# First attention: two heads of a pair in different 64-row halves of TensorE's array

### What does this kernel compute?

```python
q = (x @ Wq.T + bq).reshape(b, n, H, HD)
k = (x @ Wk.T + bk).reshape(b, n, H, HD)
v = (x @ Wv.T + bv).reshape(b, n, H, HD)
score = jnp.einsum('bihd,bjhd->bhij', q, k)
attn = jax.nn.softmax(score / SQRT_D, axis=-1)
o = jnp.einsum('bhij,bjhd->bihd', attn, v).reshape(b, n, f)
```

### What does the change do?

The heads of a pair move to rows 0 and 64 of both tiles. A max product contracts 48 rows and a score product 51, in place of 96 and 99. The zeroing of `QZ` goes, and `QZ` loses its head axis. Each of the three rows of a group's maxima is loaded once per half, in six transfers instead of three.

```diff
+HALF = 64
-                    row = hp * KROWS
+                    row = hp * HALF
...
-                                eng.dma_start(QZ[row:row + D, p, :, hp, :], src[hp, k * D:(k + 1) * D].rearrange("r (x t) -> r x t", t=T)
+                                eng.dma_start(QZ[row:row + D, p, :, :], src[hp, k * D:(k + 1) * D].rearrange("r (x t) -> r x t", t=T)
...
-                        zero(QZ[:, 1].rearrange("p a s t -> p (a s t)"), s_frame)
...
-                        nc.gpsimd.memset(QZ[:, 0, :, :, :], 0.0).then_inc(s_frame, 1)
...
-                                row = 2 * KROWS + m
-                                sp.dma_start(QZ[row:row + 1, p, 2 * g:2 * g + 2, :, :].rearrange("p a h (b t) -> p (a h b) t", t=P),
-                                             mrow[:, xp, m, :]).then_inc(s_mrow[xp], 16)
+                                for hp in range(2):
+                                    row = hp * HALF + KROWS + m
+                                    sp.dma_start(QZ[row:row + 1, p, 2 * g:2 * g + 2, :].rearrange("p a (b t) -> p (a b) t", t=P),
+                                                 mrow[hp * 8:hp * 8 + 8, xp, m, :]).then_inc(s_mrow[xp], 16)
...
-                                col = (u // 2) * 8 + (i % 2) * 4 + 2 * (u % 2) + i // 2
+                                col = (i % 2) * 8 + (u // 2) * 4 + 2 * (u % 2) + i // 2
...
-                            return QZ[0:rows, p, slot, hp, :], KS[0:rows, p, slot, :]
+                            at = slice(hp * HALF, hp * HALF + rows)
+                            return QZ[at, p, slot, :], KS[at, p, slot, :]
...
-                                q, kk = heads(p ^ over, hp, 2 * g2 + pl, 2 * KROWS)
+                                q, kk = heads(p ^ over, hp, 2 * g2 + pl, KROWS)
...
-                                q, k = heads(p, j % 2, 2 * g + j // 2, 2 * KROWS + MROWS)
+                                q, k = heads(p, j % 2, 2 * g + j // 2, KROWS + MROWS)
```

More of the change, by code:

```diff
@@ L209, in prep @@
                 s_w, s_x, s_hn, s_one = sem("weights_loaded"), [sem("first_x_loaded"), sem("x_loaded")], sem("half_neg_set"), sem("ones_set")
-                s_frame, s_vframe = sem("frames_set"), sem("value_frame_zero")
+                s_frame, s_vframe, s_vset = sem("frames_set"), sem("value_frame_zero"), sem("value_frame_set")
                 s_st, s_sm, s_var, s_ps = sem("stats_ready"), sem("small_step"), sem("var_ready"), sem("pool_step")
@@ L236, in step @@
                                 sp.wait_ge(s_scr[0], WRITES)
-                                sp.wait_ge(s_frame, 3)
+                                sp.wait_ge(s_frame, 1)
                                 load_qk(sp, QZ, KS, s_qk, 0, 0, (0, 1))
@@ L281, in _ @@
                         nc.scalar.mul(VA[:, :, :, 17:18].rearrange("p a b c -> p a (b c)"),
-                                      unit_col[:, :].unsqueeze(2).to_broadcast([P, 2, TT * H]), 1.0).then_inc(s_frame, 1)
+                                      unit_col[:, :].unsqueeze(2).to_broadcast([P, 2, TT * H]), 1.0).then_inc(s_vset, 1)
                     @block.gpsimd
@@ L478, in attention @@
                 s_wet, s_wes, s_wsc = s("router_transposed"), s("router_in_sbuf"), s("router_written")
-                QK_LOADS, M_LOADS = 16 * 18, 16 * MROWS
+                QK_LOADS, M_LOADS = 16 * 18, 16 * 2 * MROWS
                 SM, AVB, MISC = 3, 5, 7
@@ L1527, in build @@
                 lg = sb("lg", [P, NT, E], FP32, v_stack)
-                QZ = sb("QZ", [P, 2, 8, 2, T], BF16, v_stack)
+                QZ = sb("QZ", [P, 2, 8, T], BF16, v_stack)
                 KS = sb("KS", [P, 2, 8, T], BF16, v_stack)
```

### What did one profiled run look like?

The page is one execution under the profiler, slowest core; times in us unless marked ns, Lnnn a source line. Parts: engine busy times, 40 slices in busy tenths (PEclk is TensorE's granted clock), DMA queues, the critical chain, the costliest instruction groups (busy, mean ns, idle before and its releaser), DMA issues. The chain is left out here.

```text
span 1727.4 us, 23300 instructions
## 1 busy us (share of the span) xinstructions
PE 1512.5 (88%) x6235; PEld 860.5 (50%) x6235; DVE 1310.7 (76%) x1908; ACT 869.8 (50%) x1531; POOL 607.4 (35%) x486
## 2 busy tenths in 40 slices
PE   3669999999999799999999999966888989889896
PEld 2422222222222387787787877843454544455554
DVE  5766777777777667767777677676899899899986
ACT  3536666666666666666666666641233232332331
POOL 7221111111111133333333333324465465565554
PEclk7769999999999999999999999986888788888887
DMA  2522101110110301011010110000000000000000
GB/s 75 127 52 38 38 14 26 37 37 12 27 37 1 133 5 68 0 67 66 1 68 14 53 67 1 0 19 0 1 1 7 1 7 6 0 6 7 1 7 13
DMA packets 39157, 49.23 MB, mean 28 GB/s; under 512 B 8237, under 2 KB 34991, under 8 KB 37296
## 3 DMA queue, kind: packets, MB, share of 16 engines
q1 hardware_dynamic: 37792, 48.12, 9.9%
q10 hardware_dynamic: 1296, 0.34, 0.1%
HBM read 39.52 MB, written 8.52 MB: 28 GB/s over the span
## 5 line engine op out<-in xcount | busy, mean ns | idle before, releaser
L661 DVE TENSOR_REDUCE mx_a<-ps 128x1 f32<-128x512 f32 x512 | 326.7, 684 | 130.0 <-PE ps L771 126.8
L599 ACT ACTIVATE PR_a<-ps 128x512 f32<-128x512 f32 x512 | 283.4, 600 | 97.4 <-PE ps L791 88.4
L1022 DVE SCALAR_TENSOR_TENSOR h_e<-ps,bias,act_a_e 128x512 f32<-128x512 f32 x256 | 192.0, 750 | 145.5 <-PE ps L1056 97.8
L1490 PE MATMUL ps<-prod,ident 128*128 128x256 f32 x512 | 246.6, 650 | 9.8 <-DVE sc L1343 6.4
L771 PE MATMUL ps<-KS,QZ 96*128 96x512 bf16 x512 | 204.8, 401 | 26.0 <-DMA iota_a<-in_iota 12.0
L954 POOL TENSOR_TENSOR y_w_e<-y_e,weB_e 128x512 f32<-128x512 f32 x64 | 83.0, 1297 | 375.2 <-ACT y_e L981 375.2
L791 PE MATMUL ps<-QZ,KS 99*128 99x512 bf16 x512 | 194.5, 385 | 21.1 <-ACT PR_a L599 20.5
L1054 PE MATMUL ps<-xf_hi,w_hi_e 128*128 (+1 forms) x512 | 203.4, 397 | 9.7 <-DVE h_e L1022 5.2
L1055 PE MATMUL ps<-xf_lo,w_hi_e 128*128 (+1 forms) x512 | 204.0, 398 | 0.0
L1056 PE MATMUL ps<-xf_hi,w_lo_e 128*128 (+1 forms) x512 | 203.3, 397 | 0.0
L1043 DVE TENSOR_TENSOR h_lo_e<-h_e,h_hi_e 128x512 fp32r<-128x512 f32 x256 | 199.1, 778 | 0.0
(11 more groups left out here) (206 smaller groups left out, 2449.1 us busy)
## 6 DMA issues: line engine op xcount, KB each, us to landing
weB_e<-wscr SPq DMA_DIRECT2D x8, 2048.0 KB, 9.5
QZ<-qscr SPq DMA_DIRECT2D x96, 64.0 KB
qscr<-part_p SPq DMA_DIRECT2D x16, 192.0 KB, 2.7
kscr<-part_p SPq DMA_DIRECT2D x16, 192.0 KB, 2.7
KS<-kscr SPq DMA_DIRECT2D x16, 192.0 KB
x_tok<-in_x SPq DMA_DIRECT2D x8, 256.0 KB, 6.1
KS<-kscr SPq DMA_DIRECT2D x16, 128.0 KB
out<-oS SPq DMA_DIRECT2D x8, 256.0 KB, 2.3
```

What stands on the lines that cost most here:

```text
L599: nc.scalar.activation(PR[:, u % 2, j, :], ps[:, pos % 3, :], ACT.Exp, scale=scale).then_inc(s_pr, 1)
L661: nc.vector.reduce_max(mx[:, g % 2, col:col + 1], ps[:, SM + i % 2, :], AX.X).then_inc(s_mxr, 1)
L1022: nc.vector.scalar_tensor_tensor(h32[:, ft % 2, :], ps[:, B_BANK + ft % 2, :], bias[:, ep, FT + ft:FT + ft + 1], act_a[:, ft % 2, :], ALU. ...
L1490: last = nc.tensor.matmul(ps[:, SC, 0:HH], ident[:, :], terms[:, d, :], start=d == 0, stop=d == D - 1)
```

### What were the times without the change?

| what | number |
|---|---|
| profiled execution, span | 1727.4 us |
| first attention | about 120 us to 590 us of the span |
| TensorE / VectorE / ScalarE busy from 320 to 420 us | 91.73 / 72.63 / 65.01 us of 100 |
| TensorE's granted clock from 220 to 520 us | 1.00 |
| score loads of two successive sequences start at | 366.58 and 424.45 us |
| zeroing of QZ: GpSimd, ScalarE | 6.92 us, 7.03 us, both before 25 us |
| issue of three row loads of the maxima on SyncE's queue | 1.77 us |

### What did the forecast say?

It took the first attention to be bound by a TensorE-VectorE loop, 3.19 us of each 3.62 us step; 10 us from overlap and at most 2 us from the zeroing led to 1722 us, 8 times in 10 between 1698 and 1738 us.

### What happened to the run time?

Run time went up by 4.5%.

The changed kernel took 1826.38 us (median of four) against 1732.56 us before; the ratio is 1.0446 (95% interval 1.0416 to 1.0476). The ratio leaves two of the four runs out: 1811.11 and 1811.45 us (mean granted clock 0.847 and 0.843) are in it, 1841.30 and 1856.75 us (0.823 and 0.812) are not. The profiled execution is the one of 1811.11 us, with a span of 1809.3 us.

A forecast was written before the change was run, and what follows sets the result against it.

The forecast's parts named there:

- The step that failed: First attention: a product with half the rows still streams 512 columns, so none becomes shorter by itself.
- The loop: First attention, TensorE and VectorE waiting for each other: 3.19 us of a step's 3.62 us, which stay.
- The gain from overlap: First attention: score product beside next max product, up to 0.22 us in steps with TensorE late; 10 us counted of 28.
- the second max product behind a value block: First attention: it waits for VectorE's first reduction anyway, so overlap at that 0.22 us pair gains nothing.
- The strongest rival: First attention: half changes and value block column tiles drain the array, 0.1 us per step, 13 us, about 1748 us; slower 0.12.
- the end of the zeroing: Early in the kernel: removing the zeroing gives at most 2 us.
- the wait of 1.47 us for VectorE behind the zeroing: Early GpSimd chain: GpSimd waited another 1.47 us for VectorE, so removing the zeroing gives at most 2 us.
- the doubled row loads: Row loads of each group: about 1.8 us more issue per group of 14 us, off the path.

### Why was the prediction wrong?

**The main cause.** The change makes TensorE run much of the first attention at 1.2 instead of 2.4 GHz. The mean granted clock from the first to the last value block fell from 1.00 to 0.77, and that stage grew from 449.5 to 534.4 us, by 84.9 us, where the whole span grew by 81.9 us. An estimate from these numbers: at a mean of 0.77 some 46% of the stage, 246 us, ran at the lower level, and there a plain step took 4.81 instead of 3.30 us, which makes 77 us of the 84.9. What lowers the clock is that every score and max product has 48 or 51 rows within one half of the array, instead of 96 or 99 rows across both. With all of the change kept but 96 rows per product the kernel took 1733.93 us, 1.000 of before, at a clock of 0.99 between 160 and 520 us. With 48 rows per product and both heads in the same half, the clock lay at 0.50 in that stretch and the kernel took 2004.29 us.

**The step that failed.** The prediction said that a product with half the rows streams the same 512 columns, so that none becomes shorter by itself, and its sum let none become longer. That holds at equal clock: products are recorded with 0.38 to 0.39 us before and after at 1.00. It said nothing of the clock and so carried every duration over from the kernel before, as measured at 1.00. At 0.50 a max product takes 0.61 us, a value block 1.93 instead of 1.06 us.

**The loop was right, and it shows the price.** The prediction said that a step of the attention is bound by a loop: max product to reduction, two reductions, max and score product, value block to the next max product. At the full clock after the change this is 0.42 + 1.33 + 0.22 + 0.31 + 1.00 = 3.28 us, where 0.22 us lie between the max and the score product and 0.31 us between the score product and the value block (the prediction had 0.22 us for the latter); plain steps measure 3.30 us, 3.31 us before. At the low clock the sum is 0.64 + 1.33 + 0.40 + 0.56 + 1.87 = 4.80 us, and the steps measure 4.81 us. Only VectorE's two reductions keep their length.

**The gain from overlap was not there.** The prediction counted 10 us. Overlap came, and further than predicted: two max products were recorded within 0.39 us and two score products within the next 0.38 us, while the prediction let only a score product run beside the next max product. The Trainium skill (TensorE: Matmul & The Clock Gate, part 3) says that products in different row groups run concurrently, and this trace agrees. But the loop at the full clock does not pass through these products: the last eight steps of a sequence took 28.37 us at 1.00, the same eight before 28.45 us. Nor does the second max product behind a value block wait for VectorE's first reduction, as the prediction had it: before, it started 0.22 us after the score product ahead of it, just as that reduction began.

**The strongest rival came out on the right side, mostly for the wrong reason.** It had the kernel slower by 13 us, from draining the array at changes between halves and the value block's column tiles. Between a score product and the value block 0.31 us pass in both kernels, so the change adds none there. It does add time where a sequence puts 128-row transposes or its output projection between the products, in four of its 16 steps. The timeline shows it around the four transposes of an output, first in the changed kernel, then in the one with 96 rows per product:

```profile
446.83 0.38 PE L774 MATMUL ps<-QZ,KS 51*128 51x512 bf16 x1
447.14 0.66 PE L795 MATMUL ps<-ident,OA_a 128*128 128x128 f32 x4
447.73 0.43 PE L754 MATMUL ps<-KS,QZ 48*128 48x512 bf16 x2
```

```profile
198.44 0.38 PE L774 MATMUL ps<-QZ,KS 99*128 99x512 bf16 x1
198.66 0.60 PE L795 MATMUL ps<-ident,OA_a 128*128 128x128 f32 x4
199.10 0.38 PE L754 MATMUL ps<-KS,QZ 96*128 96x512 bf16 x1
```

From the score product to the next max product 0.90 us pass with 51 rows and 0.66 us with 99. At the full clock the four steps take 3.83, 3.97, 4.30 and 3.83 us instead of 3.59, 3.83, 4.01 and 3.59 us, 0.91 us more; one other step is 0.26 us shorter (3.30 instead of 3.56 us). An estimate from these: 0.65 us per sequence, some 5 us over eight, which the clock does not explain. Where three 128-row products were added to each step of the changed kernel, 0.32 us instead of 0.22 us passed from one of them to the 51-row product behind it. The Trainium skill (TensorEngine Tiling (Array Packing), key properties) says that changing the tiling mode drains the engine, and this step agrees with it.

**Smaller terms.** The prediction gave at most 2 us to the end of the zeroing. The first value block started 4.6 us earlier (2.4 us with 96 rows per product, where the zeroing is gone too), and GpSimd's early chain 3.3 us earlier: the wait of 1.47 us for VectorE behind the zeroing did not bound the gain, as VectorE's result itself came earlier without the zeroing. Why it did was not tried. The prediction put the doubled row loads off the path, at 1.8 us more of issue per group. With them and 96 rows the kernel took as long as before, but they were not quite off it: issuing six took 4.07 us in place of 1.84 us before, the key loads are issued behind them on the same queue, and a max product then waits for the keys, in the changed kernel three times:

```profile
225.59 0.38 PE L754 MATMUL ps<-KS,QZ 48*128 48x512 bf16 x1 [0.85 <-DMA KS<-kscr]
```

The three waits are 2.1 us together, the six with 96 rows per product 5.2 us; the kernel before has none. That the row loads cause them was not tried by itself.

**How far the cause is closed.** Adding one, two and three 128-row products to each step of the changed kernel raised the clock from 0.81 to 0.94, 0.97 and 0.99 between 160 and 520 us, and the kernel took 1768.55, 1757.41 and 1789.69 us instead of 1811; these products also fill time in which TensorE stood idle, so it is the run with both heads in one half, recorded busy for 358.54 of 360 us at 0.50, that sets the rows apart from the idle time. With three, the clock averaged 0.98 over the attention and it still took 57.0 us more than before. Most of that is put down to the extra products, at most 0.15 us for each of 384, but it was not taken apart. Left open: whether rows in use or half-array products as such count, since every product with fewer rows here also lay within one 64-row half; and whether the idle time of the changed kernel (8.36 us of 10 busy at the full clock, 9.46 us before) helps to decide when its clock falls.

### What carries over to other kernels?

Before narrowing a matmul's rows, ask what clock the stage is granted and whether the wider product, padded with zeros, is what keeps it there; here the zeros made no product longer, and dropping them cost 4.5%. Ask also whether TensorE's stream is on the path: here packing two products into the array gained nothing, as the path ran through reductions and a value block that the packing does not touch. When durations of untouched instructions grow (the value block from 1.06 to 1.93 us), read the granted clock of that stretch first.

### What did the runs show of the hardware?

- Recorded busy time does not tell the clock: with 48-row products TensorE was recorded busy for 358.54 of 360 us at 0.50, with 96-row products for 328.11 of 360 us at 0.99. The Trainium skill (TensorE: Matmul & The Clock Gate, part 1) says that the gate follows how busy TensorE has lately been; by recorded busy time these two runs say otherwise, and the rows of its products have to be read beside it.
- Products of different halves pass their neighbours: in program order max, score (one half), max, score (the other), the two max products were recorded within the same 0.39 us (443.31 us), ahead of both score products (443.53 us).
- Going between products of 48 to 51 rows and 128-row instructions took time that going between 96 to 99 and 128 rows did not: 0.90 instead of 0.66 us around four transposes, all at the full clock.
- Useless work can pay: 128 extra products of 128 rows, one a step, made the changed kernel about 43 us faster (1811 to 1768.55 us), though it stayed slower than the kernel before.
